# A layer with routed experts: x normalised on VectorE, experts picked for two chunks at a time

## What was changed

VectorE takes the normalisation from ScalarE, which makes the upper halves only. Each tile gets a place of its own, so that no tile waits for GpSimd to have read an earlier one. The picking runs twice, each time over two chunks, and begins when the tanh of the second of them is there; its work space moves into the places of the first normalised tiles. The semaphore of the selection goes up by one after the first batch and by two after the second, where it went up by one after each of chunks 1, 2 and 3.

```diff
+        ss = eq[:, :, :, :].rearrange("p a k e -> p (a k) e")[:, J:3 * J, :]
+        xn_late = xgt[:, 0:(NT - J) * 2 * D].bitcast(F32).rearrange("p (j d) -> p j d", d=D)
+        xn_of = lambda j: xn[:, j, :] if j < J else xn_late[:, j - J, :]
+        room = xn[:, :, :].rearrange("p j d -> p (j d)")
+        pr = room[:, 0:6 * 2 * J * G].rearrange("p (g s) -> p g s", s=6)
...
-                    nc.gpsimd.tensor_tensor(xn16[:, j, 1, :], xn[:, j % J, :], xn16[:, j, 0, :], ALU.subtract)\
+                    nc.gpsimd.tensor_tensor(xn16[:, j, 1, :], xn_of(j), xn16[:, j, 0, :], ALU.subtract)\
...
-            def normalise(c):
-                act.wait_ge(rstd_ready, c + 1)
+            def normalised(c):
                 for j in range(c * J, (c + 1) * J):
-                    if j >= J:
-                        act.wait_ge(xlo_ready, j - J + 1)
-                    nc.scalar.activation(xn[:, j % J, :], xs[:, j, :], ACT.Identity, scale=rstd[:, j:j + 1],
-                                         bias=shift[:, j:j + 1]).then_inc(xn_ready, 1)
-                    if j > c * J:
-                        high_x(j - 1)
-                high_x((c + 1) * J - 1)
+                    high_x(j)
             def high_x(j):
                 act.wait_ge(xn_ready, j + 1)
-                nc.scalar.activation(xn16[:, j, 0, :], xn[:, j % J, :], ACT.Copy).then_inc(xhi_ready, 1)
+                nc.scalar.activation(xn16[:, j, 0, :], xn_of(j), ACT.Copy).then_inc(xhi_ready, 1)
...
-                    act.wait_ge(picked, c - 1)
+                    act.wait_ge(th_used, 1)
...
-            def pick(c):
-                dve.wait_ge(th_ready, c + 1)
-                dve.drain()
-                nc.vector.tensor_scalar(ss[:, :, :], th[:, c % 2, :, :], 0.5, 0.5, ALU.mult, ALU.add)
-                dve.drain()
-                s4 = ss[:, :, :].rearrange("p j (g e) -> p (j g) e", e=EG)
+            def normalise(c):
+                dve.drain()
+                for j in range(c * J, (c + 1) * J):
+                    nc.vector.tensor_scalar(xn_of(j), xs[:, j, :], rstd[:, j:j + 1], shift[:, j:j + 1], ALU.mult, ALU.add)\
+                      .then_inc(xn_ready, 1)
+            def pick(b):
+                J2 = 2 * J
+                dve.wait_ge(th_ready, 2 * b + 2)
+                dve.drain()
+                nc.vector.tensor_scalar(ss, th[:, :, :, :].rearrange("p c j e -> p (c j) e"), 0.5, 0.5, ALU.mult, ALU.add)\
+                  .then_inc(th_used, 1)
+                if b == 0:
+                    nc.vector.memset(masked[:, :, E:E + 8], NONE)
+                dve.drain()
+                s4 = ss.rearrange("p j (g e) -> p (j g) e", e=EG)
...
-                for j in range(J):
+                for j in range(J2):
                     nc.vector.max(top_g[:, j, :], gsum[:, j, 0:G])
...
-                for j in range(J):
+                for j in range(J2):
                     nc.vector.match_replace(emark[:, j, :], top_e[:, j, :], masked[:, j, :], MARK)
                 dve.drain()
-                if c in ROUTED_CHUNKS:
-                    nc.vector.tensor_scalar(selm[:, first_routed(c):first_routed(c + 1), :], emark[:, DENSE[c]:J, 0:E],
-                                            MARK, None, ALU.is_ge).then_inc(selm_ready, 1)
-                nc.vector.scalar_tensor_tensor(gate[:, c * J:(c + 1) * J, :], emark[:, :, 0:E], MARK, ss[:, :, :],
-                                               ALU.is_ge, ALU.mult).then_inc(picked, 1)
+                n0, n1 = first_routed(2 * b), first_routed(2 * b + 2)
+                skip = J2 - (n1 - n0)
+                nc.vector.tensor_scalar(selm[:, n0:n1, :], emark[:, skip:J2, 0:E], MARK, None, ALU.is_ge)\
+                  .then_inc(selm_ready, sum(c // 2 == b for c in ROUTED_CHUNKS))
+                nc.vector.scalar_tensor_tensor(gate[:, b * J2:(b + 1) * J2, :], emark[:, :, 0:E], MARK, ss, ALU.is_ge, ALU.mult)
...
             spread(0)
             shifts(0)
+            normalise(0)
             dve.wait_ge(consts_ready, 1)
             nc.vector.scalar_tensor_tensor(brlo[:, :], br_sb[:, :], WR_SCALE, brhi[:, :], ALU.mult, ALU.subtract)
             nc.vector.scalar_tensor_tensor(wrlo[:, :, :], wr_sb[:, :, :], WR_SCALE, wrhi[:, :, :],
...
             spread(1)
             spread(2)
             shifts(1)
+            normalise(1)
             spread(3)
             shifts(2)
+            normalise(2)
             shifts(3)
-            for c in range(NCH):
-                pick(c)
-                if c == BLOCKS[0]:
-                    weigh(c)
+            normalise(3)
+            for b in range(NCH // 2):
+                pick(b)
+                if b == BLOCKS[0] // 2:
+                    weigh(BLOCKS[0])
             dve.wait_ge(count_ready, 1)
```

More of the change, by code:

```diff
@@ L160, in build @@
         th = sb("th", [P, 2, J, E])
-        ss = sb("ss", [P, J, E])
         scratch = sb("scratch", [P, 9 * 2 * NG])
         cut = lambda at, n: scratch[:, at:at + n]
-        pr = cut(0, 6 * J * G).rearrange("p (g s) -> p g s", s=6)
-        masked = cut(6 * J * G, J * (E + 8)).rearrange("p (j e) -> p j e", j=J)
-        emark = cut(6 * J * G + J * (E + 8), J * (E + 8)).rearrange("p (j e) -> p j e", j=J)
         ra = cut(0, 2 * ROPE).rearrange("p (j d) -> p j d", j=2)
@@ L172, in build @@
         ghalf = gnewt.bitcast(I32)
[L173 to L177, removed]
+        gsum = sb("gsum", [P, 2 * J, 2 * G])
+        top_g = sb("top_g", [P, 2 * J, 8])
+        gmark = sb("gmark", [P, 2 * J, 2 * G])
+        gmask = sb("gmask", [P, 2 * J, G])
+        top_e = sb("top_e", [P, 2 * J, 8])
         wsum = sb("wsum", [P, J])
@@ L211, in build @@
         xb = xgt[:, :].bitcast(F32).rearrange("p (j d) -> p j d", d=D)
+        xn_late = xgt[:, 0:(NT - J) * 2 * D].bitcast(F32).rearrange("p (j d) -> p j d", d=D)
+        xn_of = lambda j: xn[:, j, :] if j < J else xn_late[:, j - J, :]
+        room = xn[:, :, :].rearrange("p j d -> p (j d)")
+        pr = room[:, 0:6 * 2 * J * G].rearrange("p (g s) -> p g s", s=6)
+        masked = room[:, 6 * 2 * J * G:6 * 2 * J * G + 2 * J * (E + 8)].rearrange("p (j e) -> p j e", j=2 * J)
+        emark = room[:, 6 * 2 * J * G + 2 * J * (E + 8):6 * 2 * J * G + 4 * J * (E + 8)].rearrange("p (j e) -> p j e", j=2 * J)
         one_a = hots[:, 0]
@@ L255, in build @@
         selm_ready = sem("selm_ready")
-        picked = sem("picked")
+        th_used = sem("th_used")
         gate_ready = sem("gate_ready")
@@ L746, in early @@
                 high(k)
-            normalise(0)
+            normalised(0)
             copy_x(0)
-            normalise(1)
+            normalised(1)
             tanh_z(0)
@@ L753, in _ @@
             copy_x(1)
-            normalise(2)
+            normalised(2)
             tanh_z(1)
@@ L757, in _ @@
             copy_x(2)
-            normalise(3)
+            normalised(3)
             tanh_z(2)
@@ L1116, in pick @@
                 dve.drain()
-                nc.vector.tensor_reduce(gsum[:, :, 0:G], pr[:, :, :].rearrange("p (j g) s -> p j g s", j=J), AX.X, ALU.max)
+                nc.vector.tensor_reduce(gsum[:, :, 0:G], pr[:, :, :].rearrange("p (j g) s -> p j g s", j=J2), AX.X, ALU.max)
                 dve.drain()
-                for j in range(J):
+                for j in range(J2):
                     nc.vector.max(top_g[:, j, :], gsum[:, j, 0:G])
@@ L1129, in pick @@
                 by_group = lambda a: a[:, :, 0:E].rearrange("p j (g e) -> p j g e", e=EG)
-                nc.vector.tensor_tensor(by_group(masked), by_group(ss),
-                                        gmask[:, :, :].unsqueeze(3).broadcast_to([P, J, G, EG]), ALU.mult)
+                nc.vector.tensor_tensor(by_group(masked), ss.rearrange("p j (g e) -> p j g e", e=EG),
+                                        gmask[:, :, :].unsqueeze(3).broadcast_to([P, J2, G, EG]), ALU.mult)
                 dve.drain()
-                for j in range(J):
+                for j in range(J2):
                     nc.vector.max(top_e[:, j, :], masked[:, j, 0:E])
@@ L1175, in _ @@
             nc.vector.memset(gsum[:, :, G:2 * G], NONE)
-            nc.vector.memset(masked[:, :, E:E + 8], NONE)
             nc.vector.memset(ones16[:, :], 1.0)
```

## What the kernel has to compute

```python
xn = layernorm(x)
s = sigmoid(xn @ Wr.T + br)                      # router, 32 experts in 8 groups of 4
group_w = top_k(s.reshape(T, 8, 4), 2)[0].sum(-1)
top_g = top_k(group_w, 4)[1]                     # 4 of 8 groups stay
idx = top_k(where(in_top_g, s, 0), 6)[1]         # 6 of 32 experts
w = s[idx] / s[idx].sum(-1, keepdims=True) * 2.5
moe = sum_e gate[:, e] * (square(relu(xn @ W1[e].T)) @ W2[e].T)
shared = square(relu(xn @ Ws1.T)) @ Ws2.T
Q = relu(rope(xn @ W_Q)); H = tanh(Q + hh_b)
out = x + swap(group_norm(H)) * silu(shared + moe)
```

## Baseline

| | |
|---|---|
| profiled execution | 386.9 us, span 385.1 us |
| TensorE matmul busy | 312.1 us (81%) |
| VectorE busy | 268.9 us (70%) |
| ScalarE busy | 240.5 us (62%) |
| GpSimd busy | 218.0 us (57%) |
| mean granted TensorE clock | 0.949 |
| 17.8 to 41.2 us: PE, VectorE, ScalarE, GpSimd busy | 16.01, 19.57, 18.78, 16.32 of 23.40 us |
| 41.2 to 61.6 us: the same | 16.61, 17.19, 17.73, 17.15 of 20.40 us |

### Its profile

One profiled execution on the slowest core, in us unless ns is written; L12 is line 12 of the kernel. 1 busy time (PEld: TensorE's weight loads), 2 busy tenths in 40 slices (PEclk: granted clock), 3 DMA queues, 4 the chain that ended last, 5 costly groups with the idle time before them and its releaser, 6 DMA issues.

```text
span 385.1 us, 8188 instructions
## 1 busy us (share of the span) xinstructions
PE 312.1 (81%) x2716; PEld 236.4 (61%) x2716; DVE 268.9 (70%) x634; ACT 240.5 (62%) x383; POOL 218.0 (57%) x232
## 2 busy tenths in 40 slices
PE   0585985999997978779798887898896997898973
PEld 0353643667766766667576675775573786786842
DVE  4688879998954376747558663458845886599866
ACT  4878799555485676766667575795635644444431
POOL 1966889755776364464663645600174675566750
PEclk9998699899999989999989999999996999899978
DMA  8951160244782365463644646433786665568832
GB/s 267 390 175 55 41 206 11 91 167 137 256 251 88 110 197 160 130 200 113 190 127 153 190 129 200 137 125 112 217 290 195 171 192 131 164 167 203 203 107 83
DMA packets 38762, 62.89 MB, mean 163 GB/s; under 512 B 5026, under 2 KB 26690, under 8 KB 38722
## 3 DMA queue, kind: packets, MB, share of 16 engines
q1 hardware_dynamic: 31474, 42.57, 34.3%
q0 software_dynamic: 7248, 19.80, 18.8%
HBM read 46.66 MB, written 15.70 MB: 162 GB/s over the span
## 4 chain that ended last, share of the span: by engine, by line
PE 56%; DVE 13%; issue 9%; ACT 6%; DVEq 5%; DMA 4%; POOL 2%; another core or an unknown queue 2%; ACTq 2%; POOLq 0%; SPq 0%
PE hp L947 5%; PE rot L909 5%; PE dp L1004 4%; PE hp L932 4%; PE dp L1001 4%; PE hp L945 4%; PE dp L1003 4%; PE hp L946 4%; PE hp L934 3%; PE bp L892 3%; PE rot L960 2%; PE rot L962 2%; PE hp L933 2%; DVE xs L1284 2%
## 5 line engine op out<-in xcount | busy, mean ns | idle before, releaser
L607 POOL DMA_INDIRECT xgt<-xtab,ids x91 | 91.9, 1010 | 66.8 <-PE rot L909 37.6
L617 POOL DMA_INDIRECT wst<-ytab,slot x60 | 62.2, 1036 | 64.3 <-DMA ytab<-wst 27.3
L688 ACT ACTIVATE hf<-hf 128x512 f32<-128x512 f32 (+1 forms) x80 | 49.9, 623 | 74.4 <-DVE hf L1260 48.8
L1277 DVE COPY wst<-rot 128x512 f32<-128x512 f32 (+1 forms) x35 | 23.7, 681 | 53.1 <-PE rot L962 44.0
L1001 PE MATMUL dp<-wt,hhi 128*128 128x256 f16 x204 | 57.8, 283 | 3.4 <-ACT xs L722 2.9
L1004 PE MATMUL dp<-wt,hhi 128*128 128x256 f16 x204 | 57.6, 283 | 1.1 <-issue 1.0
L1003 PE MATMUL dp<-wt,hlo 128*128 128x256 f16 x204 | 57.8, 283 | 0.6 <-issue 0.6
L693 ACT ACTIVATE hhi<-hf 128x512 f16<-128x512 f32 (+1 forms) x80 | 49.9, 624 | 5.7
L946 PE MATMUL hp<-xh,wt 128*128 128x512 f16 (+1 forms) x148 | 51.4, 347 | 2.0 <-issue 2.0
L945 PE MATMUL hp<-xh,wt 128*128 128x512 f16 (+1 forms) x148 | 51.3, 347 | 1.5 <-issue 1.1
L947 PE MATMUL hp<-xh,wt 128*128 128x512 f16 (+1 forms) x148 | 51.5, 348 | 0.9 <-issue 0.9
(11 more groups left out here) (174 smaller groups left out, 703.6 us busy)
## 6 DMA issues: line engine op xcount, KB each, us to landing
gate_bc<-gtab SPq DMA_DIRECT2D x48, 256.0 KB
ytab<-wst SPq DMA_DIRECT2D x45, 256.0 KB
wst<-in_wts SPq DMA_DIRECT2D x17, 512.0 KB, 5.4
xs<-in_x SPq DMA_DIRECT2D x4, 512.0 KB, 5.9
xgt<-in_x SPq DMA_DIRECT2D x4, 512.0 KB, 6.2
out<-xgt SPq DMA_DIRECT2D x16, 128.0 KB
xtab<-xn SPq DMA_DIRECT2D x3, 512.0 KB, 2.9
xgt<-xtab,ids POOLq DMA_INDIRECT x91
```

The costliest lines, as they stand in the source:

```text
L607: nc.gpsimd.indirect_dma_start(xg[:, a % XRING, :, :].rearrange("p h d -> p (h d)"), None, xtab, bass.IndirectOffsetOnAxis(ids[:, a:a + 1] ...
L617: nc.gpsimd.indirect_dma_start(yk[:, n % KRING, :], None, ytab, bass.IndirectOffsetOnAxis(slot[:, n // K, n % K:n % K + 1], 0))\
L688: nc.scalar.activation(hf[:, k % HP, 0:width(k)], hf[:, k % HP, 0:width(k)], ACT.Square, scale=W_SCALE ** (-0.5 if gated else -1.0))
```

## Timing with the edit

Change in run time: +2.7%.

The changed kernel takes 396.38 us (median of ten runs, 394.63 to 398.28), beside 386.13 us for the kernel before on the same chip: the ratio is 1.0273, with a 95% interval of 1.0235 to 1.0311. It is 10.2 us slower. The ratios in this document count fast runs alone, so they differ a little from the quotients of the medians. The profiled execution has a span of 394.2 us, after 385.1.

What follows compares the result with a forecast made beforehand. Until about 62 us a four-engine chain, its end set by how early TensorE gets early units and VectorE its counts; relu 11 us later, bases 5 us later, some regained, summed to 6 us: 391.7 us, range 387.5 to 397.5.

Steps and rivals of the forecast that it cites:

- TensorE waits at k = 2 for the second batch: TensorE, before unit 2: chunk 2's selection appears only with chunk 3's, so unit 2's relu starts near 54 us, 11 us later.
- The second batch lasts 9 us and 1 more beside GpSimd: VectorE's picking of chunks 2 and 3: 9 us, between 5.7 and 11.4, plus 1 us of disturbance, ending at 52.6 us.
- The last tanh comes 1 us later: VectorE's normalisation of chunk 1 stands before chunk 3's statistics, delaying roots and GpSimd's lower halves: last tanh 1 us later.
- What ScalarE sheds buys little: ScalarE's normalisations ran while TensorE did the router and a first product, so removing them gains little; no size given.
- The bases (where each expert's slots start) come 5 us later: At k = 6, behind unit 3's relu plus 2 us of TensorE: copy of the bases near 60 instead of 54.9 us.
- ScalarE wins some of its delay back: ScalarE, 11 us late, regains some in waits such as the 4.1 us at 75 us; summed loss 6 us.
- The batch as the cause: VectorE's picking in batches costs more than its normalisation: unit 2's relu 11 us later, against 1 us for the last tanh.

## Afterwards

### Why the prediction was right on the side and short on the size

The main cause: TensorE's program reads the selection of chunk 2 at k = 2, ahead of units 2 to 4, and the change brings that selection at 52.0 instead of 41.1 us. TensorE and ScalarE do nothing from 43.4 to 52.0 us, work that ran beside VectorE's picks before comes after them, and the kernel goes from 386.13 to 396.38 us. Of the 10.1 us by which TensorE's count reaches VectorE later (61.09 after 50.95 us), 8.1 are this work behind the selection; 1.8 are the later last tanh and 0.3 the longer pick. With TensorE's reading alone put later, at k = 5, the ratio to the kernel before fell from 1.0273 to 1.0108; the same edit of the kernel before moved nothing that can be measured (1.0022, interval 0.9972 to 1.0072).

- **TensorE waits at k = 2 for the second batch.** Forecast, and right. The relu of unit 2 was forecast near 54 us, 11 us later; it came at 54.01, 10.8 us later. That it agrees to the tenth is luck: the last tanh came later than forecast, the batch was shorter, and TensorE took longer from the selection to the relu.
- **The second batch lasts 9 us and 1 more beside GpSimd.** Measured 8.6 us, from 43.39 to 51.96, with GpSimd busy for 4.59 us of them. With TensorE's reading put later, and GpSimd busy for 8.58 us, the batch took 9.0 us; with the normalisation back on ScalarE as well, 10.2 us. The forecast started from a misread row: the pick of 5.7 us for a chunk that it calls undisturbed had GpSimd at work for 4.21 us, beside 7.44 in that of 8.2 us. With picks by chunk and VectorE normalising, chunk 3 took 5.13 us while GpSimd worked 0.68 us.
- **The last tanh comes 1 us later, since VectorE normalises chunk 1 ahead of chunk 3's statistics.** Right in kind, too small: VectorE started on the last tanh at 43.39 instead of 41.63 us, 1.8 us later. GpSimd began the lower halves of chunk 1 at 19.70 instead of 17.80 us, and with ScalarE normalising again, and the batches kept, VectorE had the last tanh at 41.37 us.
- **What ScalarE sheds buys little.** The move as a whole bought nothing: with ScalarE normalising again, and the batches kept, the ratio was 1.027, and 1.0273 without. What ScalarE's saving would buy without VectorE's later tanh, no run separates.
- **The bases (where each expert's slots start) come 5 us later, and ScalarE wins some of its delay back, 6 us in sum.** This step failed. The bases came 10.5 us later (65.44 instead of 54.92 us). I had hung them on the relu of unit 3 and 2 us of TensorE. The relu came where forecast (57.35 us), but from it to the copy of the bases it took 8.1 us, and had taken 8.4 in the kernel before (46.53 to 54.92): the term was mis-sized. In truth TensorE does all of its work of units 2 to 4 between the selection and the count (8.07 us busy from 52.0 to 60.1), and VectorE then takes 4.4 us from the count to the copy of the bases (61.09 to 65.44), for the number of tiles and the weights of chunk 1. By the traces, that made the delay of VectorE's chain as long as that of ScalarE's, so ScalarE's wait for VectorE at the first dense units stayed (3.98 us at 85.72 us, after 4.13 at 75.04), and a delay of 10.7 us was still there when the first slots were transposed (116.23 instead of 105.52, the two lines below). The loss was 10.2 us and not 6.
- **The batch as the cause.** I put the loss on the batches, with 1 us for the move to VectorE. The batches alone cost 2.7%, but the move alone, with picks by chunk, cost 2.4%: before, VectorE picked from 18.57 to 41.3 us with no gap over 0.3 us, so normalisations ahead of the picks, which start 7 us later (25.61), end the pick of chunk 2 at 48.4 us. The two costs don't add up: TensorE waits once, and the selection that it waits for was there at 48.4 us with the move alone, at 50.4 with the batches alone and at 52.0 with both, after 41.1.

The first slots on TensorE, before and after:

```profile
105.52 1.06 PE L909 MATMUL rot<-id,xgt 128*128 128x128 f16 x16
116.23 1.06 PE L908 MATMUL rot<-id,xgt 128*128 128x128 f16 x16
```

What stays open: how much of the last 1.1%, with TensorE's reading put later, is the move. With the normalisation back on ScalarE as well the ratio was 1.0038 (0.9996 to 1.0081), which overlaps with 1.0108 (1.0047 to 1.0170). Open too is how much of a late count the dense stretch regains. In that kernel the bases came 3.8 us later than before (58.70 us) and the first slots 3.0 us (108.54), and by the ratio about 1.5 us were left at the end, with an interval that includes none. And the move alone was not run with the late reading, so that its 2.4% come from the wait is read from its trace (5.46 us at k = 2), not tested.

### What to carry to other kernels

Before joining two pieces of work into a batch, look up who reads the result of the first piece, and what stands behind that read in the reader's program: here TensorE's units 2 to 4 stood for 8.97 us behind a wait whose result they don't need. The batch of 8.6 us was shorter than its two parts (5.7 and 8.2 us), and yet the kernel lost 10 us, 8 of them because work of TensorE that had run beside the second part now ran after it. If the batch is wanted, the read has to move behind the work that doesn't need it, and the engine that takes over other work has to be free at that time, and not only on the mean over the span: VectorE was busy for 70% of the span, but had hardly a gap while it picked.

### What the runs showed of the hardware

The normalisation of one tile on VectorE, 128 x 256 in float32, took 0.41 us undisturbed and up to 1.25 us while GpSimd worked. By groups, the changed kernel:

```profile
4.22 1.41 DVE L1091 BATCH_NORM_STATS2 stats<-xs 128x6 f32<-128x256 f32 x4 [3.16 <-DMA xs<-in_x]
...
7.75 1.77 DVE L1108 TENSOR_SCALAR xn<-xs,rstd,shift 128x256 f32<-128x256 f32 x4
...
10.15 1.39 DVE L1091 BATCH_NORM_STATS2 stats<-xs 128x6 f32<-128x256 f32 x4
...
16.54 1.39 DVE L1091 BATCH_NORM_STATS2 stats<-xs 128x6 f32<-128x256 f32 x4
...
21.88 3.67 DVE L1108 TENSOR_SCALAR xgt<-xs,rstd,shift 128x256 f32<-128x256 f32 x4
```

```profile
L1108 DVE TENSOR_SCALAR xgt<-xs,rstd,shift x12: 395/709/1245, 14.5 to 24.8; 128x256 f32<-128x256 f32 x12
L1108 DVE TENSOR_SCALAR xn<-xs,rstd,shift x4: 407/411/793, 7.8 to 8.7; 128x256 f32<-128x256 f32 x4
```

The last four tiles took 3.67 us, twice the 1.77 us of the first four; GpSimd was making lower halves and halves of weights from 19.70 to 27.39 us. The statistics of four tiles took 1.39 us at 10.15 us, while GpSimd made lower halves, and 1.41 us at 4.22 us, while GpSimd stood idle. The Trainium skill, "SBUF — State Buffer", section "Who interferes with whom", says that VectorE in its two-port mode and GpSimd take a shared pair of ports in turns, and that the later of the two waits for the other's whole instruction; the stretched normalisations would agree with that if they ran in this mode, but no run here shows the mode, and none took GpSimd's work away. So work that is moved to VectorE beside a busy GpSimd is not to be priced by its undisturbed duration.

While TensorE stood idle from 43.40 to 51.97 us its granted clock was 0.50, the lower level of 1.2 GHz; units 2 to 4 then took 7.71 us (52.53 to 60.24), the first 3.79 us at a granted clock of 0.50 and 3.59 us from 56.49 us on at 1.00. In the kernel before the same units took 7.68 us (41.70 to 49.38), and the first 3.79 us were at 0.50 there too, behind a stretch in which TensorE was busy for 1.95 of 5.00 us (36.2 to 41.2). So the idle stretch cost its own length, and the clock behind it nothing more.
